# One down matmul for the high and low parts of an expert's last 48 inner rows

### What is the reference?

```python
# block 1, for each of 8 experts
gu = x @ gate_up_proj[e].T
gate, up = (gu[:, :I_MOE], gu[:, I_MOE:])          # I_MOE = 176
cur = jax.nn.silu(gate) * up @ down_proj[e].T
out = out + cur * combine[:, e:e + 1]
# block 2, for each of 16 experts (w1, w2, w3 in bf16)
h = silu(x @ w1.T) * (x @ w3.T)
y = y + (h @ w2.T) * we[:, None]
# around both
x = x + s * g          # s: attention, g: silu of the mixture
```

### Which lines change?

The product h is written once more: its last 48 columns stand also at columns 192 to 239, so that after the transpose rows 0 to 47 and rows 64 to 111 of the second half hold the same values. ScalarE's copy makes both high; VectorE then overwrites rows 64 to 111 with the low part. The down weights of these 48 rows stand in both places too, so that one contraction takes high and low together. The first block issues five down matmuls a tile (it had six), the second three (it had four). The loads, the splits and the casts of the last 48 rows of the down weights are done twice.

```diff
--- before.py
+++ after.py
@@ -59,6 +59,8 @@
 RETS = 8
 ROW = D + 2
 ROUND = 8388608.0
+HALF = 64
+REST, AGAIN = slice(0, INNER - P), slice(HALF, HALF + INNER - P)
 TOGETHER = 4
 
 
@@ -427,9 +429,8 @@
                 return [(stage[:, at:at + ROWS[0]], guh0[:, k, g, :], gul0[:, k, g, :])]
             e = slice(4 * (n - 2 * KT), 4 * (n - 2 * KT) + 4)
             raw_ = stage[:, at:at + 8 * D].rearrange("p (e k d) -> p e k d", e=4, k=2)
-            rest = slice(0, INNER - P)
-            return [(raw_[:, :, 0, :], dnh0[:, e, 0, :], dnl0[:, e, 0, :]),
-                    (raw_[rest, :, 1, :], dnh0[rest, e, 1, :], dnl0[rest, e, 1, :])]
+            return [(raw_[:, :, 0, :], dnh0[:, e, 0, :], dnl0[:, e, 0, :])] + \
+                   [(raw_[rows, :, 1, :], dnh0[rows, e, 1, :], dnl0[rows, e, 1, :]) for rows in (REST, AGAIN)]
 
         def piece_landed(n):
 
@@ -496,7 +497,8 @@
                 else:
                     e = slice(4 * (n - 2 * KT), 4 * (n - 2 * KT) + 4)
                     sp.dma_start(dst[0], w0_rows[0:P, e, 2 * KT * P:WCOLS]).then_inc(w_landed[n % 2], 16)
-                    sp.dma_start(dst[1], w0_rows[P:INNER, e, 2 * KT * P:WCOLS]).then_inc(w_landed[n % 2], 16)
+                    for copy in (1, 2):
+                        sp.dma_start(dst[copy], w0_rows[P:INNER, e, 2 * KT * P:WCOLS]).then_inc(w_landed[n % 2], 16)
 
             sp.wait_ge(s_xn, NTOK)
             for n in range(PIECES):
@@ -611,8 +613,9 @@
             for n in range(4):
                 e = slice(4 * n, 4 * n + 4)
                 sp.dma_start(dn_stage[:, n, :, 0:D], w1_rows[0:P, e, 2 * KT * P:WCOLS]).then_inc(s_stage, 16)
-                sp.dma_start(dn_stage[0:INNER - P, n, :, D:2 * D], w1_rows[P:INNER, e, 2 * KT * P:WCOLS])\
-                  .then_inc(s_stage, 16)
+                for rows in (REST, AGAIN):
+                    sp.dma_start(dn_stage[rows, n, :, D:2 * D], w1_rows[P:INNER, e, 2 * KT * P:WCOLS])\
+                      .then_inc(s_stage, 16)
             first_slots(1)
             expert_rows(1)
             for n in range(YRING):
@@ -1072,18 +1075,22 @@
                     pe.wait_ge(s_sb[1], after(NSEQ))
                     pe.wait_ge(dn_dve, 4)
                     pe.wait_ge(dn_act, 2)
-                first = True
-                for a, w, ready in ((hth0, dnh0, et_hi), (hth0, dnl0, et_hi), (htl0, dnh0, et_lo)) if L == 0 \
-                        else ((hth1, dn1, et_hi), (htl1, dn1, et_lo)):
-                    pe.wait_ge(ready, tile(L, j + 1))
-                    for k in range(2):
-                        if L:
-                            w_ = w[k].rearrange("p e d -> p (e d)")[:, ds(expert * D, D)]
-                        else:
-                            w_ = w.rearrange("p e k d -> p (e k d)")[:, ds(expert * (2 * D) + k * D, D)]
-                        mm = pe.matmul(PS[6 + j % 2][:, 0:D], a[:, j % 2, k * P:(k + 1) * P], w_,
-                                       start=first, stop=(k == 1 and a is htl[L]))
-                        first = False
+                high, low = hth[L][:, j % 2, 0:P], htl[L][:, j % 2, 0:P]
+                both_parts = hth[L][:, j % 2, P:2 * P]
+                if L:
+                    terms = (high, 0, dn1), (low, 0, dn1), (both_parts, 1, dn1)
+                else:
+                    terms = (high, 0, dnh0), (high, 0, dnl0), (low, 0, dnh0), (both_parts, 1, dnh0), (both_parts, 1, dnl0)
+                for n, (a, k, w) in enumerate(terms):
+                    if n == 0:
+                        pe.wait_ge(et_hi, tile(L, j + 1))
+                    if a is low:
+                        pe.wait_ge(et_lo, tile(L, j + 1))
+                    if L:
+                        w_ = w[k].rearrange("p e d -> p (e d)")[:, ds(expert * D, D)]
+                    else:
+                        w_ = w.rearrange("p e k d -> p (e k d)")[:, ds(expert * (2 * D) + k * D, D)]
+                    mm = pe.matmul(PS[6 + j % 2][:, 0:D], a, w_, start=(n == 0), stop=(n == len(terms) - 1))
                 mm.then_inc(ey_ps, 1)
 
             def experts(L, between):
@@ -1761,7 +1768,7 @@
 
             silu(0)
             act.wait_ge(st_ps, after(12 * NSEQ))
-            act.wait_ge(s_stage, 128)
+            act.wait_ge(s_stage, 192)
             first_down_weights(0)
             first_down_weights(2)
             outputs_copy(NSEQ - 1)
@@ -2060,14 +2067,20 @@
                     dve.wait_ge(eg_silu, tile(L, j + 1))
                     if j >= 2:
                         dve.wait_ge(et_ps, tile(L, j - 1))
-                    dve.tensor_tensor(hs[L][:, j % 2, 0:INNER], PS[2 + j % 2][:, INNER:2 * INNER], gs[L][:, j % 2, :],
+                    if j == 0:
+                        dve.wait_ge(pads_set, once(L, 1))
+                    up, g = PS[2 + j % 2][:, INNER:2 * INNER], gs[L][:, j % 2, :]
+                    dve.tensor_tensor(hs[L][:, j % 2, 0:INNER], up, g, ALU.mult)
+                    dve.tensor_tensor(hs[L][:, j % 2, P + HALF:HALF + INNER], up[:, P:INNER], g[:, P:INNER],
                                       ALU.mult).then_inc(eh_set, 1)
 
                 def hT_low(j):
                     dve.wait_ge(et_hi, tile(L, j + 1))
                     if j >= 2:
                         dve.wait_ge(ey_ps, tile(L, j - 1))
-                    dve.tensor_tensor(htl[L][:, j % 2, :], PS[4 + j % 2][:, 0:D], hth[L].bitcast(F32)[:, j % 2, :],
+                    high, bank = hth[L].bitcast(F32)[:, j % 2, :], PS[4 + j % 2]
+                    dve.tensor_tensor(htl[L][:, j % 2, 0:P], bank[:, 0:P], high[:, 0:P], ALU.subtract)
+                    dve.tensor_tensor(hth[L][AGAIN, j % 2, P:2 * P], bank[AGAIN, P:2 * P], high[AGAIN, P:2 * P],
                                       ALU.subtract).then_inc(et_lo, 1)
 
                 for n in range(SLOTS[L] + 2):
@@ -2285,11 +2298,12 @@
 
             def last_down_weights():
 
-                dve.wait_ge(s_stage, 128)
+                dve.wait_ge(s_stage, 192)
                 dve.wait_ge(dn_zero, 1)
                 for n in range(0, 4, 2):
-                    dve.tensor_copy(dn1[1][0:INNER - P, 4 * n:4 * n + 8, :],
-                                    dn_stage[0:INNER - P, n:n + 2, :, D:2 * D]).then_inc(dn_dve, 1)
+                    for rows in (REST, AGAIN):
+                        ins = dve.tensor_copy(dn1[1][rows, 4 * n:4 * n + 8, :], dn_stage[rows, n:n + 2, :, D:2 * D])
+                    ins.then_inc(dn_dve, 1)
 
             def attention(u):
```

### What does the profiler show before the change?

How to read it: one execution, slowest core, us unless ns; L and a number is a source line. 1 busy time by engine, 2 the same in 40 slices (tenths; PEclk the granted TensorE clock), 3 DMA queues, 4 the chain that set the end, 5 groups by cost and what they waited for, 6 DMA issues and landing times.

```text
span 658.6 us, 12705 instructions
## 1 busy us (share of the span) xinstructions
PE 597.0 (91%) x4224; PEld 476.0 (72%) x4224; DVE 413.7 (63%) x1080; ACT 306.6 (47%) x654; POOL 182.6 (28%) x202
## 2 busy tenths in 40 slices
PE   4989997999999999989868887999999989999984
PEld 4768886999998888778544554666667658888653
DVE  6466657655545365666678476666565377778477
ACT  2323433566554433543235453454345556677542
POOL 0237540210005450500124020335422005666300
PEclk9699999999999999999977889999999999999998
DMA  8903571644414990234418132663969205565462
GB/s 318 322 35 122 167 210 46 248 126 122 127 67 123 288 300 13 61 129 99 100 39 226 35 65 86 174 159 108 242 154 225 72 9 148 168 177 155 148 195 97
DMA packets 82088, 93.98 MB, mean 143 GB/s; under 512 B 18335, under 2 KB 74610, under 8 KB 80210
## 3 DMA queue, kind: packets, MB, share of 16 engines
q1 hardware_dynamic: 68618, 68.04, 37.0%
q0 software_dynamic: 6864, 18.79, 9.0%
q10 hardware_dynamic: 6544, 6.34, 3.6%
HBM read 51.44 MB, written 41.57 MB: 141 GB/s over the span
## 4 chain that ended last, share of the span: by engine, by line
PE 70%; DVE 18%; DMA 5%; issue 4%; ACT 3%; SPq 1%; ACTq 0%; POOLq 0%; DVEq 0%; POOL 0%
PE bank L958 11%; PE bank L1047 10%; PE bank L1084 7%; PE bank L1143 4%; PE bank L790 4%; PE bank L978 3%; PE bank L883 3%; PE bank L1061 3%; DVE mneg L2157 2%; PE bank L1224 2%; PE bank L994 2%; PE bank L1179 2%; PE bank L1206 2%; PE bank L835 2%; DVE xn L1835 2%
## 5 line engine op out<-in xcount | busy, mean ns | idle before, releaser
L2157 DVE TENSOR_REDUCE mneg<-bank 128x2 f32<-128x512 f32 (+1 forms) x96 | 62.5, 685 | 32.7 <-PE bank L1181 32.2
L706 POOL DMA_INDIRECT rets<-results,slot_of x32 | 34.0, 1062 | 104.9 <-DMA results<-ys 66.5
L776 POOL DMA_INDIRECT results_by_token<-ys,logits x47 | 45.8, 974 | 62.0 <-DVE logits L2057 41.9
L2018 DVE TENSOR_TENSOR hf<-bank,sg 128x512 f32<-128x512 f32 x33 | 22.7, 689 | 46.3 <-PE bank L958 46.3
L2063 DVE TENSOR_TENSOR hs<-bank,gs 128x176 f32<-128x176 f32 x86 | 29.3, 341 | 35.1 <-ACT gs L1539 35.1
L1179 PE MATMUL bank<-KS,QS 99*128 99x256 bf16 (+1 forms) x256 | 36.5, 250 | 15.2 <-DVE mneg L2157 11.2
L674 POOL DMA_INDIRECT slots<-gu,slot_of x32 | 31.1, 973 | 64.5 <-DVE gu L1895 33.2
L1508 ACT ACTIVATE sg<-bank 128x512 f32<-128x512 f32 x33 | 19.8, 599 | 58.5 <-PE bank L958 58.5
L1643 ACT ACTIVATE exps_first_keys<-bank 128x512 f32<-128x512 f32 x64 | 35.0, 597 | 24.4 <-PE bank L1208 24.3
L1539 ACT ACTIVATE gs<-bank 128x176 f32<-128x176 f32 x86 | 27.2, 318 | 39.2 <-PE bank L1047 39.0
L657 POOL DMA_INDIRECT slots<-xn,slot_of x32 | 35.1, 1098 | 34.8 <-issue 27.5
(11 more groups left out here) (247 smaller groups left out, 1650.0 us busy)
## 6 DMA issues: line engine op xcount, KB each, us to landing
projection_parts<-parts SPq DMA_DIRECT2D x8, 768.0 KB, 4.2
QS<-projection_parts SPq DMA_DIRECT2D x16, 384.0 KB
KS<-projection_parts SPq DMA_DIRECT2D x16, 384.0 KB
slots<-zrow ACTq DMA_DIRECT2D x1, 6063.0 KB, 29.1
xn<-slots SPq DMA_DIRECT2D x47, 129.0 KB, 2.2
slots<-zrow SPq DMA_DIRECT2D x1, 4992.0 KB, 20.5
xn<-slots SPq DMA_DIRECT2D x39, 128.0 KB, 2.2
results<-ys SPq DMA_DIRECT2D x39, 128.0 KB, 1.7
```

Of the source, the lines that this page charges most:

```text
L776: pool.indirect_dma_start(out=returned_dram, out_offset=bass.IndirectOffsetOnAxis(ap=returns_to[:, j:j + 1], axis=0), in_=ys1[:, j % YRING ...
L2157: dve.tensor_reduce(mneg[:, qt, first:first + 2 * heads - 1:2], PS[6 + p % 2][:].rearrange("p (n k) -> p n k", n=heads), AX.X, ALU.max, ne ...
```

### What were the times without the change?

| | |
|---|---|
| median of 3 runs | 662.0 us (657.89 to 662.02) |
| the profiled execution | 660.38 us, its span 658.6 us |
| PE busy | 597.0 us (91%) |
| DVE busy | 413.7 us (63%) |
| ACT busy | 306.6 us (47%) |
| POOL busy | 182.6 us (28%) |
| chain of waits, by engine | PE 70%, DVE 18%, DMA 5%, issue 4%, ACT 3% |
| chain of waits, PE lines | L958 11%, L1047 10%, L1084 7% |
| DMA | 93.98 MB, mean 143 GB/s |

### Did it help?

Run time went up by 0.8%.

The changed kernel takes 666.66 us (median of 11 runs, 662.23 to 669.53) against 662.3 us before (median of 11 runs in the same comparison, 657.89 to 663.76). The medians differ by 4.4 us. The ratio of the two, estimated from all the runs, is 1.008 with a 95% interval of 1.0054 to 1.0107: slower by 0.8%. The forecast was 657.0 us.

A forecast was written before the change was run, and what follows sets the result against it. TensorE was taken to pace both blocks, with VectorE at 1.45 us a second-block tile against TensorE's 1.40 us after the change. Terms -4.7 - 3.5 + 1.2 + 2.0 = -5.0 us gave 657.0 us, range 652 to 662.5.

The forecast's parts named there:

- The saving of a matmul: Both blocks' tiles: one down matmul fewer in each of 39 and 47 tiles, worth 0.12 us each at the full clock.
- The second block, a gain of 3.5 us: Second block's 47 tiles: 5.6 us possible, but added vector work makes a tile 1.45 us at VectorE; gain about 3.5 us.
- The first block, a gain of 4.7 us: First block's 39 tiles: one of six down matmuls removed from each, 4.7 us gained, all on the path.
- The split ahead of the first block, 1.2 us: Ahead of the first block: a third 48x1024 subtraction on each weight piece, before rows TensorE awaits; 1.2 us charged.
- The casts ahead of the second block, 2.0 us: Ahead of the second block: two more 48x2048 casts, 2.35 us, in VectorE's gapless queue; 2.0 us charged.
- The other side, 665 us: Slower case: no vector overlap, second block loses 1.4 us, start-up delays double to 6.4 us; slower by over 1% 0.08.

### Why was the prediction wrong?

It said 657.0 us, faster by 5 us; the kernel got slower by 4.4 us. The main cause: one vector instruction that the change adds to every tile, the second subtraction, starts at row 64 while its neighbours start at row 0, so three vector instructions a tile no longer overlap the ones ahead of them. VectorE needs 1.58 us a tile, more than TensorE's 1.53 us before the change, and paces the second block. A second cost is the doubled preparation of the down weights: alone it made the kernel 5.9 us slower. Without the doubled weights, the kernel took 659.9 us with that instruction on rows 64 to 111 and 652.7 us with it on rows 0 to 47, and the 46 tile steps of the second block took 73.5 and 66.7 us.

- **The saving of a matmul: right.** It was put at 0.12 us each, which is 10.3 us for all 86. With one down matmul fewer and nothing else the kernel took 652.2 us, 9.4 us less, and most steps fell by 0.12 us in both blocks.
- **The second block, a gain of 3.5 us: wrong, the step that failed.** The forecast took it that neighbouring vector instructions overlap, so that the added work is 0.25 to 0.3 us a tile and VectorE ends at 1.45 us. The lengths of the new instructions came out as assumed (0.20 us for the product; 0.28 and 0.29 us for the two subtractions, 0.15 us more than the one of before). From start to start, in the trace without doubled weights, a tile's vector work is 0.25 + 0.11 + 0.30 + 0.32 + 0.08 + 0.18 + 0.34 = 1.58 us; with the subtraction on rows 0 to 47 the terms 0.30, 0.32 and 0.18 are 0.20, 0.20 and 0.06 us, 0.34 us less. The overlap assumed is there, except where the start row changes. The tiles lost 3.7 us, 7.2 us off the forecast; with the subtraction on rows 0 to 47 they gained 3.0 us over the kernel before, near the 3.5 us. With the subtraction from row 64, they took 73.5 us with three down matmuls a tile and with four.
- The rule in the Trainium skill, "VectorE: DVE Perf Modes", section "Two Vector instructions with no wait between them", a model by its own words, says: a vector instruction whose input starts in another group of 32 partitions than the last one read from that memory (SBUF and PSUM each by itself), or whose output does so, starts only when every earlier one has finished. By that rule the three are the subtraction from row 64, the small addition that labels a slot (the next to read SBUF) and the copy of the rows out of PSUM (the next to read PSUM). The trace agrees: these are the three that start 0.01, 0.03 and 0.03 us after the end of the one ahead of them.
- **The first block, a gain of 4.7 us: mis-sized.** The changed kernel gained 1.4 us there. Most steps fell from 2.12 to 2.00 us, with the vector work and without, but some single ones grew. From first to last result the block took 79.1 us before, 76.6 us with just the matmul gone, 80.8 us with just the vector work, 78.2 us with both and 77.1 us in the changed kernel: the matmuls give 2.5 us and not 4.7 us, and the vector work takes about 1.6 us of it in the runs without doubled weights. Why those single steps grew stays open. The clock adds to it: with the weights alone these tiles took 1.0 us longer, at a granted clock of 0.66 over 113 to 123 us (0.83 before; the changed kernel had 0.66 too).
- **The split ahead of the first block, 1.2 us: right.** It measured 1.3 us.
- **The casts ahead of the second block, 2.0 us: mis-sized.** They measured 2.7 us, since four casts took 4.96 us where two took 2.27 us and nothing behind them absorbed any of it; and the wait left TensorE at the lower clock for the next matmuls (0.63 us each instead of 0.38 us), 1.6 us up to the first result. With the doubled weights alone the kernel took 667.5 us, 5.9 us over its runs of the kernel before.
- **The other side, 665 us, by no overlap at all and doubled start-up delays in a lower clock:** the time was near and its kinds of cost are those of the traces, but their sizes were not. It put 1.4 us on the second block's tiles, where 3.7 us were lost with only three overlaps gone, and 6.4 us on the two start-up delays, where 4.0 us were measured and 1.6 us more at the lower clock. Its chance was part of the 0.08 for slower by over 1%. The loss of overlap does not take every instruction; one start row is enough for three.

The costs add up, between medians: 9.4 us won by the matmuls, 7.7 us given back by the vector work (659.9 for 652.2 us), 5.9 us by the doubled weights, 4.1 us slower in sum, where 4.4 us were measured. That they agree so closely is partly luck, as the runs of one of these kernels spread over 3 to 10 us and one delay of up to 2.4 us ahead of the routing stands in some of the traces and not in others.

### What carries over to other kernels?

When a contraction is filled up by stacking data on other partitions, look at which engine has to write there, and at its neighbours: an instruction that starts at row 64 among instructions from row 0 cost three overlaps here, some 0.1 us each, and not only its own length. Compute the pacing engine's time a tile from starts in a trace, not from durations, and try whether the start rows can be kept. A doubled preparation is cheap only if it isn't in the queue directly ahead of what TensorE waits for; here it cost more than half of what the saved matmuls brought, partly through the clock after the wait.

### What did the runs show of the hardware?

The overlap of VectorE's instructions depends on the start row. From row 0 to row 0 an instruction starts about 0.08 us before the one ahead of it ends (584.37 behind 584.17 + 0.28). The step to row 64 starts 0.01 us after that end, and so do, by 0.03 us, the next instruction from row 0 and the later one that is the first to read PSUM from row 0 (584.11 behind 583.93 + 0.15). Reading and writing the same tile in place made no difference: from row 0 it was 66.5 us for the 46 steps in place and 66.7 us not in place, from row 64 it was 73.5 us both ways. That the third one, two instructions later, waits too fits the rule in the Trainium skill, "VectorE: DVE Perf Modes", section "Two Vector instructions with no wait between them", which compares SBUF and PSUM start rows each with the last one of the same memory.

The casts show the same: alternating rows 0 to 47 and 64 to 111, four of them took 4.96 us up to the next instruction, where two on rows 0 to 47 took 2.27 us; twice 2.27 is 4.54 us.

The granted clock after a wait differed between traces. Behind the casts TensorE was idle 2.78 us in the changed kernel and the granted clock of 525 to 545 us was 0.91, and 0.92 with the doubled weights alone; in the kernel before and in the seven other runs it was 1.00. Ahead of the first block's second tile, after the same idle time of 1.17 us, the granted clock of 113 to 123 us was 0.83 in the kernel before and 1.00 with one matmul fewer.
